# One gathered tile in every 16 quads fetched row by row through the queues of the sync engine and ScalarE

**Profiler page.** The page is one execution under the profiler, slowest core; times in us unless marked ns, Lnnn a source line. Parts: engine busy times, 40 slices in busy tenths (PEclk is TensorE's granted clock), DMA queues, the critical chain, the costliest instruction groups (busy, mean ns, idle before and its releaser), DMA issues.

```text
span 4028.4 us, 131904 instructions
## 1 busy us (share of the span) xinstructions
PE 3427.8 (85%) x44688; PEld 2656.1 (66%) x44688; DVE 2532.9 (63%) x7141; ACT 951.7 (24%) x2801; POOL 2969.1 (74%) x3149
## 2 busy tenths in 40 slices
PE   6888888888899999999967777777778898888887
PEld 5666666666677777777755566556656666666665
DVE  4666666666656666666646655666655777777766
ACT  2222222222223333332321111111111222222222
POOL 4777777777777777777757777777777777777775
PEclk7999999999999999999989988998898899998998
DMA  6333333333344344444423333333333344334333
GB/s 190 88 88 88 87 88 87 88 88 88 89 115 120 106 117 118 111 112 119 110 75 86 86 86 86 86 86 87 85 87 94 100 110 110 103 105 109 106 102 96
DMA packets 323352, 400.91 MB, mean 100 GB/s; under 512 B 100507, under 2 KB 263855, under 8 KB 323007
## 3 DMA queue, kind: packets, MB, share of 16 engines
q0 software_dynamic: 151376, 260.30, 24.5%
q1 hardware_dynamic: 170992, 139.14, 12.0%
q10 hardware_dynamic: 894, 0.33, 0.0%
HBM read 315.02 MB, written 82.80 MB: 99 GB/s over the span
## 4 chain that ended last, share of the span: by engine, by line
POOL 41%; issue 25%; PE 23%; DMA 5%; DVE 4%; ACT 1%; POOLq 1%; ACTq 0%; DVEq 0%; SPq 0%
POOL work L642 41%; PE ps L709 9%; PE ps L670 5%; DMA work<-table,work 4%; PE ps L715 2%; PE ps L1067 2%; PE ps L656 1%; PE ps L1048 1%; PE ps L1064 1%; PE ps L1069 1%; DVE work L793 1%; DVE work L789 1%; DMA table<-work 1%; DVE work L814 1%; PE ps L658 1%
## 5 line engine op out<-in xcount | busy, mean ns | idle before, releaser
L642 POOL DMA_INDIRECT work<-table,work x3126 | 2955.6, 946 | 996.7 <-issue 929.6
L709 PE MATMUL ps<-work 128*48 128x96 f32 (+3 forms) x31260 | 1584.1, 257 | 527.7 <-DVE work L793 518.2
L709 PEld LDWEIGHTS ps<-work 128*48 128x48 f32 x31260 | 1506.0, 131 | 730.7 <-issue 617.4
L814 DVE SCALAR_TENSOR_TENSOR work<-ps,dst_win,y_all 128x192 f32<-128x192 f32 x3126 | 1085.3, 410 | 460.1 <-PE ps L670 441.6
L670 PEld LDWEIGHTS ps<-w2s,work 100*128 100x128 f32 (+1 forms) x6256 | 758.1, 192 | 351.2 <-issue 347.5
L670 PE MATMUL ps<-w2s,work 100*128 100x192 f32 (+1 forms) x6256 | 985.5, 349 | 1.1 <-ACT work L664 1.1
L788 DVE TENSOR_TENSOR work<-ps,work 128x256 f32<-128x256 f32 (+1 forms) x782 | 329.4, 421 | 918.7 <-DMA work<-table,work 918.0
L753 ACT ACTIVATE work<-ps 128x224 f32<-128x224 f32 x782 | 278.7, 356 | 2018.2 <-PE ps L715 1925.6
L715 PE MATMUL ps<-work 112*48 112x224 f32 x3120 | 584.8, 375 | 0.0
L664 ACT ACTIVATE work<-ps 100x512 f32<-100x512 f32 (+1 forms) x782 | 382.3, 489 | 222.0 <-PE ps L656 187.8
L793 DVE TENSOR_TENSOR work<-ps,work 128x384 f32<-128x384 f32 (+1 forms) x782 | 428.7, 548 | 0.0
(11 more groups left out here) (119 smaller groups left out, 903.8 us busy)
## 6 DMA issues: line engine op xcount, KB each, us to landing
acc<-work SPq DMA_DIRECT2D x1564, 42.0 KB
work<-table,work POOLq DMA_INDIRECT x3126
work<-acc SPq DMA_DIRECT2D x30, 672.0 KB
attr_sb<-attr SPq DMA_DIRECT2D x392, 24.0 KB
attr_sb<-attr SPq DMA_DIRECT2D x392, 16.0 KB
table<-work POOLq DMA_DIRECT2D x16, 240.0 KB, 5.4
x_all<-x_rows SPq DMA_DIRECT2D x15, 240.0 KB
table<-work SPq DMA_DIRECT2D x15, 240.0 KB
```

Of the source, the lines that this page charges most:

```text
L642: pool.indirect_dma_start(gath[:, QT * j + q, :], None, table[l], bass.IndirectOffsetOnAxis(ap=src_i[:, j // 2, QT * (j % 2) + q:QT * (j % ...
L709: ins = nc.tensor.matmul(ps_acc[h * HALF:h * HALF + WIN, c:c + w], onehot[:, b, q, a * WIN:(a + 1) * WIN], m, start=q == 0 and c == 0, sto ...
L814: v.scalar_tensor_tensor(onehot[:, b, q, :].rearrange("p (a w) -> p a w", a=4), ps_iota[b].unsqueeze(1).to_broadcast([P, 4, WIN]), dst_win ...
```

**Starting point.**

| | before |
| --- | --- |
| time, median of 3 | 4031.85 us (4031.02 to 4043.16) |
| the profiled execution: time, span | 4030.25 us, 4028.4 us |
| PE busy | 3427.8 us (85%) |
| POOL busy | 2969.1 us (74%) |
| DVE busy | 2532.9 us (63%) |
| ScalarE busy | 951.7 us (24%) |
| mean share of the DMA engines: software queue, hardware queue of SP | 24.5%, 12.0% |
| share of POOL's gathers in the chain that ended last | 41% (issue 25%, PE 23%) |

**Reference program.**

```python
# layer 0 (layer 1 has the same shape of edge work)
h = jax.nn.silu(edge_features @ W_fc1 / np.sqrt(NEF))
w = h @ W_fc2 / np.sqrt(RN)
e0 = h0[edge_src]                    # h0, h1: node table, 64 + 96 numbers a row
e1 = h1[edge_src]
m0a = w0 * e0 * y0
m0b = w3 * jnp.einsum('eui,ei->eu', e1, y1) / np.sqrt(3.0)
m1a = (w1 * e0)[:, :, None] * y1[:, None, :]
m1b = w2[:, :, None] * (e1 * y0[:, :, None])
ns = jax.ops.segment_sum(mid_s, edge_dst, num_segments=N) * inv
nv = jax.ops.segment_sum(mid_v, edge_dst, num_segments=N) * inv
...
x = _layernorm(x + layer0(x, ...))
x = _layernorm(x + layer1(x, ...))
```

**Modification.** In the first 208 quads of a layer the loop is now unrolled by 16 quads. In the groups after the first, and once more in the quad group that follows the 208, POOL leaves out the fourth tile of the fourth quad: 13 tiles a layer. Its 128 rows are fetched one at a time: the sync engine issues rows 64 to 127, five a quad behind quads 3 to 15 of the group before, ScalarE rows 0 to 63, six a quad behind quads 4 to 7 and five behind quads 8 to 15. Both read the row numbers into registers from a new tile, which 13 element-wise DMAs fill in the setup. At the second quad of the group ScalarE copies the 128 rows from their landing tile into the slot of the ring that DVE reads. Waits that count gathered tiles are adapted.

```diff
@@ -49,9 +49,13 @@
 LOOPED = 14
 LEFT = NQ - FIRST - STEPS * LOOPED
 LATE = 8
+AID = 16
+AIDED = 3
+AIDS = FIRST // AID
+AID_FIRST = (AID + AIDED + 1) * QT - 1
 PEN, END = LOOPED + 1, LOOPED + 2
 BANK = 7
-assert ACC + S0 == 4 * P and STEPS < LEFT and FIRST % QT == 0 and TRASH >= N and N + WIN < NPAD and HT <= P
+assert ACC + S0 == 4 * P and STEPS < LEFT and FIRST % AID == 0 and AID % QT == 0 and TRASH >= N and N + WIN < NPAD and HT <= P
 assert CH * (LOOPED + 1) + 4 == TILES and NC == END + 1 and CH * (SETS - 1) + 1 == TILES
 
 
@@ -130,6 +134,8 @@
         scvs = [sb(f"scvs{l}", [3 * V0, FEAT]) for l in range(2)]
 
         attr = sb("attr_sb", [2 * V0, 2, QT * P])
+        aid_src = sb("aid_src", [1, AIDS, P], I32)
+        aid_rows = sb("aid_rows", [P, FEAT])
         lim = sb("lim", [P, 8])
         lim_r = sb("lim_r", [8, 1])
         flag_f = sb("flag_f", [1, 1])
@@ -223,6 +229,7 @@
         z_loaded = sem("z_loaded")
         dst_loaded = sem("dst_loaded")
         src_loaded = sem("src_loaded")
+        aid_loaded = sem("aid_loaded")
         y_loaded = sem("y_loaded")
         x_loaded = [sem(f"x_loaded{n}") for n in range(3)]
         xb_loaded = sem("xb_loaded")
@@ -292,6 +299,8 @@
             s.carry = sem(f"l{l}_carry")
             s.rows_out = sem(f"l{l}_rows_out")
             s.added = sem(f"l{l}_added")
+            s.aided = sem(f"l{l}_aided")
+            s.aid_in = {name: sem(f"l{l}_aid_in_{name}") for name in ("sp", "act")}
             s.start = s.rows_out
             s.loaded = s.attr_in[0]
             return s
@@ -336,26 +345,49 @@
         v = nc.vector
 
 
-        def quads(eng, step, hook, late):
-
-            for j in range(QT):
-                step(0, j)
-            with eng.Fori(1, FIRST // QT) as it:
-                for j in range(QT):
-                    step(it, j)
+        def quads(eng, step, hook, late, aid=lambda g, j: None):
+
+            for j in range(AID):
+                step(j // QT, j % QT, 0, QT * (j // QT + 1))
+                aid(0, j)
+            with eng.Fori(1, AIDS) as g:
+                for j in range(AID):
+                    step(g * (AID // QT) + j // QT, j % QT, g if j == AIDED else 0,
+                         (AID - (j % QT == AIDED)) * g + QT * (j // QT + 1))
+                    aid(g, j)
+
+            def gathers(it, j):
+                return QT * it + (QT - AIDS if j == AIDED else QT)
 
             def steps_of(c):
                 for j in range(STEPS):
-                    step(FIRST // QT + c * (STEPS // QT) + j // QT, j % QT)
+                    aided = isinstance(c, int) and c == 0 and j <= AIDED
+                    it = FIRST // QT + c * (STEPS // QT) + j // QT
+                    step(it, j % QT, AIDS if aided and j == AIDED else 0, gathers(it, j % QT))
                     hook(c, j)
+                    if aided:
+                        aid(AIDS, j)
             steps_of(0)
             with eng.Fori(1, LOOPED) as c:
                 steps_of(c)
             for j in range(LEFT):
-                step((FIRST + STEPS * LOOPED) // QT + j // QT, j % QT)
+                it = (FIRST + STEPS * LOOPED) // QT + j // QT
+                step(it, j % QT, 0, gathers(it, j % QT))
                 if j < STEPS:
                     hook(LOOPED, j)
                 late(j)
+
+        def aid_values(eng, g, p0, n):
+
+            return nc.values_load_multi_w_load_instructions(
+                aid_src[0:1, bass.ds(g, 1), p0:p0 + n].rearrange("a g p -> a (g p)"), engines=(eng.engine,),
+                skip_runtime_bounds_check_because="node numbers of the graph")[1]
+
+        def aid_gather(eng, name, l, g, p0, n):
+
+            for i, row in enumerate(aid_values(eng, g, p0, n)):
+                eng.dma_start(aid_rows[p0 + i:p0 + i + 1, :], table[l][bass.ds(row, 1), :]
+                              ).then_inc(edges[l].aid_in[name], 16)
 
         def chunks_all(eng, hook, late, last):
 
@@ -413,6 +445,10 @@
                     sp.dma_start(z_all[:, :], t["z"]).then_inc(z_loaded, 16)
                     sp.dma_start(dst_i, t["dst_pt"]).then_inc(dst_loaded, 16)
             sp.dma_start(src_all[:, :], t["src_pt"]).then_inc(src_loaded, 16)
+            for g in range(AIDS):
+                c = AID_FIRST + g * AID * QT
+                sp.dma_start(aid_src[:, g, :], t["src_pt"][:, c:c + 1].rearrange("p a -> a p"),
+                             allow_slow_non_contiguous=True).then_inc(aid_loaded, 16)
             sp.dma_start(y_all[:, :, :], t["y"]).then_inc(y_loaded, 16)
             for to, source in NODE_WEIGHTS:
                 sp.dma_start(to, source).then_inc(w_loaded, 16)
@@ -594,6 +630,10 @@
                 pool.wait_ge(tab_stored[b], 16 * len(range(b, SETS, TB)))
 
 
+        def aid_ready(eng):
+
+            eng.wait_ge(aid_loaded, 16 * AIDS)
+
         def edge_sp(sp, l, hook, late, last):
             s, nef = edges[l], layers[l]["nef"]
 
@@ -608,8 +648,9 @@
             sp.wait_ge(s.fc1, 2)
             settle(sp)
             attr_load(2, 0)
-
-            def step(it, j):
+            aid_ready(sp)
+
+            def step(it, j, aided, gathers):
                 k, b = QT * it + j, j % 2
                 g = 2 * it + 3 + j // 2
                 if b == 1 and not (isinstance(it, int) and 2 * g >= NQ):
@@ -624,7 +665,12 @@
                 for h in range(2):
                     sp.dma_start(acc[l][bass.ds(base, WIN), h * LOW:(h + 1) * LOW],
                                  flush[h * HALF:h * HALF + WIN, b, :]).then_inc(s.rows_out, 16)
-            quads(sp, step, hook, late)
+
+            def aid(g, j):
+                p0 = HALF + 5 * (j - AIDED)
+                if j >= AIDED and not (isinstance(g, int) and g == AIDS):
+                    aid_gather(sp, "sp", l, g, p0, min(5, P - p0))
+            quads(sp, step, hook, late, aid=aid)
             for b in range(2):
                 sp.wait_ge(s.attr_in[b], 32 * len(range(b, -(-NQ // 2), 2)))
             sp.wait_ge(s.rows_out, 32 * NQ)
@@ -633,12 +679,12 @@
         def edge_pool(pool, l):
             s = edges[l]
 
-            def step(it, j):
+            def step(it, j, aided, gathers):
                 if j % 2 == 0:
                     pool.wait_ge(s.rows, 2 * it + j // 2 + 1)
                 wait(pool, s.msg, QT * it + j - 3)
                 settle(pool)
-                for q in range(tiles_in(it, j)):
+                for q in range(tiles_in(it, j) - (not isinstance(aided, int) or aided > 0)):
                     pool.indirect_dma_start(gath[:, QT * j + q, :], None, table[l],
                                             bass.IndirectOffsetOnAxis(
                                                 ap=src_i[:, j // 2, QT * (j % 2) + q:QT * (j % 2) + q + 1], axis=0)
@@ -758,9 +804,10 @@
 
             hidden(0, 0)
             hidden(1, 1)
+            aid_ready(act)
             act.wait_ge(s.ready, 1)
 
-            def step(it, j):
+            def step(it, j, aided, gathers):
                 k = QT * it + j
                 if not (isinstance(it, int) and k == 0):
                     evac(k - 1, (j - 1) % 2)
@@ -771,9 +818,22 @@
                 g = 2 * (it + 1) + j // 2
                 if j % 2 == 1 and not (isinstance(it, int) and 2 * g >= NQ):
                     for q in range(2):
-                        act.wait_ge(s.gathered[j - 1 + q], 16 * QT * (it + 1))
+                        act.wait_ge(s.gathered[j - 1 + q], 16 * (gathers if q else QT * (it + 1)))
                     rows_copy(g, j // 2)
-            quads(act, step, hook, late)
+
+            def aid_copy(g):
+                for name in ("sp", "act"):
+                    act.wait_ge(s.aid_in[name], 16 * HALF * g)
+                act.wait_ge(s.msg, AID * g)
+                nc.scalar.activation(gath[:, QT * QT - 1, :], aid_rows[:, :], ACT.Copy).then_inc(s.aided, 1)
+
+            def aid(g, j):
+                p0 = 6 * (j - 4) if j < 8 else 24 + 5 * (j - 8)
+                if j == 1 and not (isinstance(g, int) and g == 0):
+                    aid_copy(g)
+                elif j >= 4:
+                    aid_gather(act, "act", l, g, p0, 6 if j < 8 else 5)
+            quads(act, step, hook, late, aid=aid)
             evac(NQ - 1, (NQ - 1) % 2)
             last()
 
@@ -815,7 +875,8 @@
                                            ps_iota[b].unsqueeze(1).to_broadcast([P, 4, WIN]),
                                            dst_win[:, bass.ds(k * QT + q, 1)],
                                            y_of(k * QT + q).to_broadcast([P, 4, WIN]), ALU.is_equal, mult)
-                dve.wait_ge(s.gathered[j], 16 * QT * it + 16 * n)
+                dve.wait_ge(s.gathered[j], 16 * gathers - 16 * (QT - n))
+                wait(dve, s.aided, aided)
                 products(b, gath[:, QT * j:QT * (j + 1), :], n).then_inc(s.msg, 1)
             quads(dve, step, hook, late)
             last()
```

**Estimate beforehand.** The prediction took POOL's gathers, 5.0 us a quad, to bound the first 208 quads of either layer. 4032 us less 32.5 saved plus 5 of setup gave about 4005; it forecast 4006 us, between 3994 and 4055.

**Effect.** The edit cost 6.5% of the run time.

| | before | after |
| --- | --- | --- |
| time, median | 4033.47 us (4031.02 to 4043.16) | 4297.93 us (4295.55 to 4302.24) |
| ratio after to before | | 1.0651, 95% interval [1.0638, 1.0664] |
| span of the profiled execution | 4028.4 us | 4300.3 us |
| first node matmul of layer 0 | at 1124.2 us | at 1279.0 us |
| from the last node matmul of layer 0 to the first of layer 1 | 1080.7 us | 1194.2 us |

The kernel became 6.5% slower. Where the time went is read from the source view of the line of the node matmuls (duration ns, then first and last start in us), L1067 in the kernel before and L1128 in the kernel after.

What follows compares the result with a forecast made beforehand.

Steps and rivals of the forecast that it cites:

- POOL paces the first 208 quads, and 26 gathers of 1.25 us come off its chain.: First 208 quads of either layer: POOL sets the pace at 5.0 us a quad; 26 fewer gathers save 32.5 us.
- The setup loses 5 us.: Setup: the 13 element-by-element index loads go where table stores wait for the DMA engines, costing 5 us.
- Six rows fit between ScalarE's evictions.: ScalarE, aided quads: one read and six row transfers take about 2.9 us, fitting closely in 3.85 us idle between evictions.
- Five rows on the sync engine fit beside its two stores as well.: Sync engine, aided quads: five row transfers a quad fit beside its two stores; no total time was given.
- A read of registers costs 0.36 us for a batch.: Both issuing engines: one register read of 0.36 us serves each batch of row numbers.
- The rival that was named: ScalarE: a register read per row makes it pace 12 of 16 quads, about 4130 us; chance of slower 0.22.

**Why the prediction was wrong.**

It forecast 4006 us (3994 to 4055), from 32.5 us saved and 5 us of setup lost. The kernel took 4297.93 us. The main cause of the outcome: in 13 of every 16 quads the sync engine needs about 6.1 us for its instructions where POOL, the pacing engine before, needs 5.0, so stores of the window are issued late and everything behind them waits. With the sync engine's half of the rows left out the kernel took 4006.79 us; with ScalarE's half left out instead it took 4293.74 us.

- **POOL paces the first 208 quads, and 26 gathers of 1.25 us come off its chain.** Right: with ScalarE's half alone, the other rows left out, the kernel took 4006.79 us, a ratio of 0.9933 [0.9916, 0.9949].
- **The setup loses 5 us.** Right: POOL's first gather came 4.3 us later, and the unrolled loop with the setup's loads but no aided rows took 4037.52 us, against 4033.11 us before.
- **Six rows fit between ScalarE's evictions.** Right in its effect, mis-sized in its terms: the batch was put at 2.9 us (2.8 by its own terms), with 0.36 us for the register read. The read of six took 0.95 us in half of the batches and 1.51 us in the other half, and with 2.4 us of transfers a batch is 3.35 or 3.9 us. The gap was put at 3.85 us, which was one row; the mean before is 3.58 us (501.4 us over 140 evictions). So half of the batches do not fit, at a price too small to see in 4006.79 us.
- **"Five rows on the sync engine fit beside its two stores as well."** This is the step that failed. No sum stood behind it. Its two stores are less than half of what the sync engine did in a quad before the change. By the instructions of the trace after, 668.2 to 673.8 us, and with the edge features of every second quad:

| sync engine, one quad | us |
| --- | --- |
| two stores with address work | 1.03 |
| its old read of the window's base, with check | 0.83 |
| waits passed and bookkeeping of semaphores | 0.3 |
| loads of edge features, every second quad 1.2 | 0.6 |
| new: read of five row numbers | 1.21 |
| new: five rows, 0.43 each with address work | 2.13 |
| sum | 6.1 |

The old work is 2.8 us, and the new work is 3.3 us. With the prediction's own terms (0.36 for the read and 5 x 0.41) the sum would have been 2.8 + 2.4 = 5.2 us, above 5.0 already. The trace of before held the number that was needed, in the waits of the sync engine from 300 to 1000 us:

```profile
SPq L274 <- ACT work L753: 321.3, 140, 3.1
```

That is 2.3 us of slack a quad, less than either sum of the new work. The prediction does not use it.

- **A read of registers costs 0.36 us for a batch.** That was the read of one number, carried over to five. Five took 1.08 us in 9 of the 13 batches, and the mean of all 13 is 0.90 us. The read and the address work together decide between a small gain and the loss: without both, but with as many transfers from fixed rows, two quads of the sync engine took 4.5 us each and the kernel 4015.78 us. Whether the read alone would decide was not run.
- **The rival that was named** put the danger in ScalarE, which would pace 12 of 16 quads and give 4130 us. The kind was right (the issuing engine paces the quad), the engine was not.

The size of the loss: ScalarE's copies of the aided tile follow each other by 91.9 us in layer 0 (10 steps between 159.7 and 1079.0 us) and by 88.9 us in layer 1 (12 steps between 2305.7 and 3372.8 us), where 16 quads of 5.0 us are 80. The starts of the stores divide this up. In layer 0 the 13 aided quads take 6.1 us each, the other three 3.4 us each, and 2.6 us go to a stop of the queue behind the branch of its loop, once in 16 quads. In layer 1 these are 5.9, 3.2 and 2.5 us. The prediction has no term for the stops. Between branch and next instruction the queue spent 56 us in 22 stops, where the kernel with the unrolled loop alone spent 5 us, so up to 51 us, a fifth of the loss, may be theirs. A stop costs time only where the queue has no slack left: with transfers from fixed rows they stayed in layer 1 (2.4 to 3.0 us each) and cost nothing that shows, 1067.9 us between the node stages against 1067.1 us without the sync engine's half and 1194.2 us in the changed kernel. What makes the queue stop was not shown. ScalarE also stops for the last rows of the tile before it copies them, 179.4 us over the 26 copies, but it is not among the twelve largest lines of the chain from 300 to 1000 us, which are nearly all the sync engine's: those rows come late because the sync engine is behind.

Time in the queue makes a loss without any transfer: with four single reads and their checks in 13 of 16 quads on the sync engine, nothing else changed from the unrolled loop, its quad was 5.27 us, the stops were back, and the kernel took 4099.80 us instead of 4037.52. The clock of TensorE does not explain it, as its mean from 300 to 700 us is 0.94 in both. The longer loops of TensorE, VectorE and POOL are no part of the loss, by the 4037.52 us of the unrolled loop alone.

**What to carry to other kernels.**

An engine that has no busy time in the profile can still be full. Before work is moved onto an issuing queue, add up all of its instructions over one period, the old ones too, or read its slack from its waits (here 2.3 us of 5.0), and hold the new work against that. A queue that issues the stores which free a buffer can set the pace of the whole pipeline, as here with rows of 640 bytes. Where a cost is taken from a row, take it at the size of the new use: a read of five registers is not a read of one. And a kernel that keeps the longer loop but leaves the new instructions out does not test the longer code of the engine that had them.

**What the runs showed of the hardware.**

The time of a read of registers from an on-chip tile depended on how many it read and on where it started. On the sync engine of the changed kernel, five numbers took 1.07 to 1.15 us, but 0.52 to 0.63 us when the place of the first of them in its row of 128, counted from zero, was a multiple of four, and four numbers from such a place took 0.31 to 0.34 us. On ScalarE five took 1.28 to 1.41 or 0.72 to 0.87 us and six took 1.51 to 1.63 or 0.86 to 1.06 us, divided in the same way. One number took 0.27 us (median) in a row of such reads, and the sync engine's own read of one number 0.36 us in the kernel before. These single reads are below a figure of the Trainium skill, DMA: Bandwidth & Descriptors, section Latency and other measured facts, which gives such a load a floor of about 0.6 us; here the measurement decides.

The issue of a one-row transfer of 640 bytes was cheaper than that of a store of 48 rows, 0.23 against 0.34 us, but the register work and the gaps around it make a row 0.43 us.

With the loop of 16 quads alone, the instruction queue q8 moved 4.39 MB where it moved 0.82 MB with loops of 4. TensorE had stops of up to 4.1 us a round, and they cost no time that can be told from the setup's, since POOL went on through them (319 gathers from 300 to 700 us, against 321 before). The sync engine's queue stopped for 2.4 to 3.0 us behind the branch of its loop in the kernels with many more instructions in it, and for 0.2 to 0.3 us with the unrolled loop alone. With transfers from fixed rows both occurred, 0.2 to 0.3 us in layer 0 and 2.4 to 3.0 us in layer 1.
